# A fused convolution, attention and experts kernel: memset waits dropped, tap products and bias row on GpSimd, indices before corner weights

### What is the reference?

```python
x = x + deform_conv_attention(group_norm(x))
#   qkv = conv3x3_depthwise(x @ w_qkv + b_qkv) + b_dw          (192 channels)
#   off, mask = small convolutions of q                          (4 groups x 9 taps)
#   k, v sampled bilinearly at pixel + tap + off (4 corners), softmax over the 9 taps
t = tokens(x)
t = t + self_attention(layer_norm(t))
t = t + top2_experts(layer_norm(t))
```

### Which lines change?

The waits for all eleven memsets leave TensorE's and VectorE's start; ScalarE waits for them, and for the constants, after it has scaled x, and VectorE after the statistics. GpSimd, after its memsets, makes the product of taps and weights, the bias row's three parts and the mask of inside pixels, which VectorE made before; the semaphore that counted these steps becomes four. VectorE keeps the split of the weights into parts. `split_queries` of the first image goes ahead of the copies of the selection. In `positions` the indices are made before the fractions and the corner weights, and the first image's slots are filled there.

```diff
@@ -93,7 +93,7 @@
     eng.sem_inc(mark, 1)
 
 
-S1, S2, SLN, S3B, S3C, S3D = 13, 14, 4, 5, 3, 20
+S1, S2, SLN, S3B, S3C, S3D = 14, 14, 4, 5, 3, 20
 
 
 def build(nc, x, consts, taps, select, out):
@@ -303,6 +303,25 @@
             pool.memset(vslot[:, :, :, HD:HD + 1], 1.0).then_inc(s["zeroed"], 1)
 
 
+            pool.wait_ge(s["loaded_d"], 16)
+            by_tap = lambda a: a.rearrange("p (k m) -> p k m", m=M)
+            pool.tensor_tensor(by_tap(wt), by_tap(start_of("dw")), start_of("wqkv").unsqueeze(1).to_broadcast([P, K2, M]),
+                               ALU.mult).then_inc(s["taps_ready"], 1)
+            wb, left, b1, b2 = spare[0:96, 0:M], spare[0:96, M:2 * M], spare16[0:96, 0:M], spare16[0:96, M:2 * M]
+            chp = Chain(pool, s["steps0p"], 0)
+            chp.link(pool.tensor_tensor(wb, start_of("bias"), start_of("bias_dw"), ALU.mult))
+            chp.link(pool.tensor_copy(b1, wb))
+            chp.link(pool.tensor_tensor(left, wb, b1, ALU.subtract))
+            chp.link(pool.tensor_copy(b2, left))
+            pool.tensor_copy(wbias[0:32, :], wb[0:32]).then_inc(s["wbias_ready"], 1)
+            pool.wait_ge(s["wbias_ready"], 1)
+            pool.tensor_copy(wbias[32:64, :], left[32:64]).then_inc(s["wbias_ready"], 1)
+            pool.wait_ge(s["wbias_ready"], 2)
+            pool.tensor_tensor(wbias[64:96, :], left[64:96], b2[64:96], ALU.subtract).then_inc(s["wbias_ready"], 1)
+            pool.wait_ge(s["wbias_ready"], 3)
+            pool.tensor_copy(inside[:, :], start_of("inside")).then_inc(s["inside_ready"], 1)
+            pool.wait_ge(s["inside_ready"], 1)
+
             for b in range(B):
 
                 pool.wait_ge(s["table_written"], b * 32 + 32)
@@ -320,8 +339,6 @@
         @block.scalar
         def _(act):
             act.wait_ge(s["loaded"], 16)
-            act.wait_ge(s["loaded_c"], 16)
-            act.wait_ge(s["zeroed"], 11)
 
             def normalise(b):
 
@@ -498,7 +515,10 @@
 
 
             act.sem_inc(s["probs_ready"], 2)
-            first_steps[0](0)
+            normalise(0)
+            act.wait_ge(s["loaded_c"], 16)
+            act.wait_ge(s["zeroed"], 11)
+            deviation(0)
 
             act.wait_ge(s["wfirst_ready"], 1)
             act.activation(wparts[2][64:], wparts[0][64:], ACT.Copy).then_inc(s["wfirst_kept"], 1)
@@ -527,7 +547,6 @@
                 last.then_inc(ready, 1)
 
             pe.wait_ge(s["loaded_c"], 16)
-            pe.wait_ge(s["zeroed"], 11)
             def first_stage(b):
                 hold(pe, s["xin_ready"], b * 2 + 2, s["pe_mark"])
                 transposes(PA, xin.rearrange("p t k c -> p t (k c)"), s["x_transposed"], P)
@@ -546,14 +565,15 @@
                             if i < 2:
                                 pe.wait_ge(s[("wfirst_ready", "wsecond_ready")[i]], 1)
                             else:
-                                pe.wait_ge(s["steps0"], 1)
+                                pe.wait_ge(s["wthird_ready"], 1)
                                 pe.wait_ge(s["wfirst_kept"], 1)
                             for k in range(K2):
                                 ky, kx = k // 3, k % 3
                                 pe.matmul(bank, w[:, k, m0:m0 + P],
                                           xparts[i // 2][:, 16 * hf + ky:16 * hf + ky + 16, kx:kx + W],
                                           start=(k == 0 and i == 0), stop=False)
-                        pe.wait_ge(s["steps0"], 2)
+                        pe.wait_ge(s["wbias_ready"], 3)
+                        pe.wait_ge(s["inside_ready"], 1)
                         pe.matmul(bank, wbias[:, m0:m0 + P], inside[:, 512 * hf:512 * hf + 512], start=False, stop=True)\
                             .then_inc(s[ready], 1)
                 def table_half(part):
@@ -569,7 +589,7 @@
                 hold(pe, s["kvpad_ready"], b * 2 + 2, s["pe_mark"])
                 table_half(0)
 
-                pe.wait_ge(s["steps0"], 4)
+                pe.wait_ge(s["filters_ready"], 1)
                 hold(pe, s["q1_kept"], b * 6 + 6, s["pe_mark"])
                 hold(pe, s["qparts_ready"], b + 1, s["pe_mark"])
                 for hf in range(2):
@@ -758,7 +778,6 @@
             V = nc.vector
             dve.wait_ge(s["loaded_c"], 16)
             dve.wait_ge(s["loaded"], 16)
-            dve.wait_ge(s["zeroed"], 11)
 
 
             def statistics(b, ch):
@@ -804,25 +823,13 @@
 
                 ch = Chain(dve, s["steps0v"], 0)
                 flat = [w.rearrange("p k m -> p (k m)") for w in wparts]
-                dve.wait_ge(s["loaded_d"], 16)
-                by_tap = lambda a: a.rearrange("p (k m) -> p k m", m=M)
-                ch.link(V.tensor_tensor(by_tap(wt), by_tap(start_of("dw")), start_of("wqkv").unsqueeze(1).to_broadcast([P, K2, M]), ALU.mult))
+                dve.wait_ge(s["taps_ready"], 1)
                 V.tensor_copy(flat[0], wt).then_inc(s["wfirst_ready"], 1)
                 dve.wait_ge(s["wfirst_ready"], 1)
                 ch.link(V.scalar_tensor_tensor(wleft, wt, 1.0, flat[0], ALU.mult, ALU.subtract))
                 V.tensor_copy(flat[1], wleft).then_inc(s["wsecond_ready"], 1)
                 dve.wait_ge(s["wsecond_ready"], 1)
-                V.tensor_tensor(flat[2][0:64], wleft[0:64], flat[1][0:64], ALU.subtract).then_inc(s["steps0"], 1)
-
-                V.tensor_copy(inside[:, :], start_of("inside"))
-                wb, left, b1, b2 = spare[0:96, 0:M], spare[0:96, M:2 * M], spare16[0:96, 0:M], spare16[0:96, M:2 * M]
-                ch.link(V.tensor_tensor(wb, start_of("bias"), start_of("bias_dw"), ALU.mult))
-                ch.link(V.tensor_copy(b1, wb))
-                ch.link(V.scalar_tensor_tensor(left, wb, 1.0, b1, ALU.mult, ALU.subtract))
-                ch.link(V.tensor_copy(b2, left))
-                V.tensor_copy(wbias[0:32, :], wb[0:32])
-                V.tensor_copy(wbias[32:64, :], left[32:64])
-                V.tensor_tensor(wbias[64:96, :], left[64:96], b2[64:96], ALU.subtract).then_inc(s["steps0"], 1)
+                V.tensor_tensor(flat[2][0:64], wleft[0:64], flat[1][0:64], ALU.subtract).then_inc(s["wthird_ready"], 1)
 
             def filter_parts():
 
@@ -832,18 +839,19 @@
                 left1, left2 = spare[64:, 0:n], spare[64:, n:2 * n]
                 p1, p2, q1, q2 = (spare16[64:, i * n:i * n + n] for i in range(4))
                 flat = [w.rearrange("p k m -> p (k m)") for w in fparts]
-                dve.wait_ge(s["steps0"], 2)
+                dve.wait_ge(s["loaded_d"], 16)
+                dve.wait_ge(s["wbias_ready"], 3)
                 ch.link(V.tensor_copy(p1, one))
                 ch.link(V.tensor_copy(q1, two))
                 ch.link(V.scalar_tensor_tensor(left1, one, 1.0, p1, ALU.mult, ALU.subtract))
                 ch.link(V.scalar_tensor_tensor(left2, two, 1.0, q1, ALU.mult, ALU.subtract))
                 ch.link(V.tensor_copy(p2, left1))
                 ch.link(V.tensor_copy(q2, left2))
-                V.tensor_tensor(flat[0][64:], p1, q2, ALU.add).then_inc(s["steps0"], 1)
-                V.tensor_tensor(flat[1][64:96], left1[0:32], p2[0:32], ALU.subtract)
-                V.tensor_copy(flat[1][96:], p1[32:]).then_inc(s["steps0"], 1)
-
-                dve.wait_ge(s["steps0"], 4)
+                ch.link(V.tensor_tensor(flat[0][64:], p1, q2, ALU.add))
+                ch.link(V.tensor_tensor(flat[1][64:96], left1[0:32], p2[0:32], ALU.subtract))
+                V.tensor_copy(flat[1][96:], p1[32:]).then_inc(s["filters_ready"], 1)
+
+                dve.wait_ge(s["filters_ready"], 1)
 
             def query_tokens(b, ch):
 
@@ -865,19 +873,21 @@
                 ch.link(V.tensor_scalar(flo[:], pos[:], ROUND, -ROUND, ALU.add, ALU.add))
                 ch.link(V.tensor_tensor(rest[:], flo[:], pos[:], ALU.is_gt))
                 ch.link(V.tensor_tensor(flo[:], flo[:], rest[:], ALU.subtract))
-                ch.link(V.tensor_tensor(frac[:], pos[:], flo[:], ALU.subtract))
-                ch.link(V.tensor_scalar(rest[:], frac[:], -1.0, 1.0, ALU.mult, ALU.add))
-
-                for k, (wy, wx) in enumerate(((rest, rest), (rest, frac), (frac, rest), (frac, frac))):
-                    V.tensor_tensor(cw[:, bass.ds(b * T, T), :, k], wy[:, :, :, 0], wx[:, :, :, 1], ALU.mult)
-
                 V.scalar_tensor_tensor(
                     rowi[:], flo[:, :, :, 1], float(G),
                     cst("row0").unsqueeze(1).to_broadcast([P, T, GK]),
                     ALU.mult, ALU.add).then_inc(s["rowi_ready"], 1)
                 dve.wait_ge(s["rowi_ready"], b + 1)
-                V.scalar_tensor_tensor(idx[:, bass.ds(b * T, T), :], flo[:, :, :, 0], float(TW * G), rowi[:],
-                                       ALU.mult, ALU.add)
+                ch.link(V.scalar_tensor_tensor(idx[:, bass.ds(b * T, T), :], flo[:, :, :, 0], float(TW * G), rowi[:],
+                                               ALU.mult, ALU.add))
+                if isinstance(b, int) and b == 0:
```

(19 more changed lines are left out.)

### What does the profiler show before the change?

One profiled execution on the slowest core, in us unless ns is written; L12 is line 12 of the kernel. 1 busy time (PEld: TensorE's weight loads), 2 busy tenths in 40 slices (PEclk: granted clock), 3 DMA queues, 4 the chain that ended last, 5 costly groups with the idle time before them and its releaser, 6 DMA issues.

```text
span 1733.5 us, 10848 instructions
## 1 busy us (share of the span) xinstructions
PE 730.3 (42%) x2792; PEld 317.8 (18%) x2792; DVE 907.5 (52%) x1238; ACT 356.1 (21%) x588; POOL 1111.5 (64%) x1167
## 2 busy tenths in 40 slices
PE   3964201710164046446535544401325455007875
PEld 1522201310133022002221101201111112003212
DVE  5313354335363357754758765744457645734636
ACT  2312001200031023223022322101212231003551
POOL 2077777777777777777777777777777777730000
PEclk9885555855576556666556777555566766555895
DMA  3112121212112121111211111121111111210000
GB/s 133 56 52 83 52 82 53 82 53 80 54 51 83 53 80 54 52 53 52 60 52 53 54 53 52 53 59 52 52 52 52 53 53 51 59 29 0 0 0 6
DMA packets 47781, 93.30 MB, mean 54 GB/s; under 512 B 22784, under 2 KB 23808, under 8 KB 47488
## 3 DMA queue, kind: packets, MB, share of 16 engines
q0 software_dynamic: 36864, 75.57, 15.7%
q1 hardware_dynamic: 10880, 17.31, 2.9%
HBM read 81.28 MB, written 11.53 MB: 54 GB/s over the span
## 4 chain that ended last, share of the span: by engine, by line
POOL 60%; issue 21%; PE 10%; DVE 6%; ACT 2%; DMA 1%; POOLq 0%; DVEq 0%; ACTq 0%
POOL arena L315 59%; PE PB L678 1%; PE PC L707 1%; PE PA L657 1%; DVE arena L1002 1%; PE PA L553 1%; DVE pmax L982 1%; PE PA L520 1%; DVE arena L929 0%; DVE arena L906 0%; DVE arena L909 0%; PE PA L579 0%; PE PD L526 0%; ACT arena L454 0%; PE PE L687 0%
## 5 line engine op out<-in xcount | busy, mean ns | idle before, releaser
L315 POOL DMA_INDIRECT arena<-neighbourhoods,arena x1152 | 1099.8, 955 | 427.3 <-issue 426.7
L906 DVE TENSOR_TENSOR arena<-arena,desk 128x2304 f32<-128x2304 f32 x32 | 81.7, 2554 | 437.9 <-DMA arena<-neighbourhoods,arena 437.3
L982 DVE TENSOR_REDUCE pmax<-PA 128x1 f32<-128x512 f32 x256 | 167.2, 688 | 84.8 <-PE PA L657 83.8
L657 PE MATMUL PA<-arena 96*128 96x512 bf16 x256 | 112.8, 463 | 218.9 <-DVE pmax L982 192.3
L454 ACT ACTIVATE arena<-PC 128x512 f32<-128x512 f32 x256 | 146.3, 596 | 203.6 <-PE PC L707 202.1
L397 ACT ACTIVATE arena<-arena 128x36 f32<-128x36 f32 x32 | 7.4, 233 | 719.2 <-DVE arena L916 719.2
L520 PE MATMUL PA<-const,arena 128*64 128x128 f32 (+1 forms) x128 | 30.4, 419 | 293.1 <-DVEq L1079 194.5
L707 PE MATMUL PC<-arena 99*128 99x512 bf16 x256 | 111.8, 458 | 60.4 <-ACT arena L454 53.4
L929 DVE TENSOR_REDUCE arena<-arena 128x64 f32<-128x2304 f32 x32 | 127.9, 3998 | 1.1
L565 PE MATMUL PE<-const,arena 128*128 128x128 f32 x80 | 19.3, 388 | 192.7 <-ACT arena L350 192.7
L657 PEld LDWEIGHTS PA<-arena 96*128 96x128 bf16 x256 | 25.2, 103 | 334.2 <-issue 330.4
(11 more groups left out here) (210 smaller groups left out, 1121.1 us busy)
## 6 DMA issues: line engine op xcount, KB each, us to landing
arena<-neighbourhoods,arena POOLq DMA_INDIRECT x1152
neighbourhoods<-arena SPq DMA_DIRECT2D x8, 1280.0 KB, 5.3
arena<-taps_in SPq DMA_DIRECT2D x1, 2768.0 KB, 11.8
const<-consts_in SPq DMA_DIRECT2D x1, 1084.0 KB, 9.2
y_out<-arena SPq DMA_DIRECT2D x4, 256.0 KB, 2.7
arena<-select_in SPq DMA_DIRECT2D x1, 768.0 KB, 13.2
xt<-x_in SPq DMA_DIRECT2D x1, 0.2 KB, 7.4
```

The source lines that it names most:

```text
L315: pool.indirect_dma_start(out=nbr[:, h, j, :], out_offset=None, in_=tables[b], in_offset=bass.IndirectOffsetOnAxis(ap=slot[:, h, j:j + 1], ...
L657: pe.matmul(s_bank[i % 2], qs[0:KS, q:q + P], ks[0:KS, k:k + 512], start=True, stop=True)\
L906: ch.link(V.tensor_tensor(prod.rearrange("p (g j c) -> p g j c", g=G, c=HC), keys, qdesk.unsqueeze(2).to_broadcast([P, G, 4 * K2, HC]), AL ...
L982: V.tensor_reduce(pmax[:, i:i + 1], s_bank[i % 2], AX.X, ALU.max).then_inc(s["max_ready"], 1)
```

### How fast was the old version?

| what | value |
|---|---|
| time, median of 3 runs (lowest, highest) | 1734.49 us (1729.45 to 1736.45) |
| the profiled execution's own time | 1735.34 us |
| its span in the trace | 1733.5 us |
| busy in it: GpSimd (POOL) / VectorE (DVE) / TensorE (PE) / ScalarE (ACT) | 64% / 52% / 42% / 21% |
| chain that ended last: POOL / issue / PE / DVE | 60% / 21% / 10% / 6% |
| mean granted TensorE clock | 0.637 |
| transfers to landing: x, constants, taps, selection | 7.4, 9.2, 11.8, 13.2 us |
| GpSimd's last memset ends at | 12.40 us |
| first gather starts at | 89.01 us |

### What was expected?

GpSimd's 1152 gathers, one per 1.25 us, bound the kernel, so the change is worth what it moves the first gather: 4.0, 2.57 and 1.1 us, summed as 7.7 us. Forecast 1727 us, range 1721 to 1732.

### What happened to the run time?

Run time stayed within half a per cent, down by 0.23%.

The changed kernel takes 1728.72 us, median of 18 runs (1726.93 to 1732.25), against 1734.3 us for the kernel before (18 runs, 1729.45 to 1736.62). The ratio is 0.9977 with a 95% interval of 0.9970 to 0.9983: 4.0 us less, 2.9 to 5.2. It is an estimate from all the runs; the two medians themselves lie 5.6 us apart. Timed once more, the ratio was 0.9968 (0.9956 to 0.9980), 5.5 us less.

A forecast was written before the change was run, and what follows sets the result against it.

The forecast's parts named there:

- x's transposes start 4.0 us earlier: At the start: without the wait for the last memset, x's transposes start near 11.2 us, not 15.17; 4.0 us saved.
- the tap product's 2.57 us: Before the convolution: the product leaves VectorE, saving 2.57 us, hidden if GpSimd takes under 6 us, which was expected.
- slower vector work beside GpSimd: On VectorE: this or extra waits for the tap product could cost 1 to 2 us, outside the sum.
- the bias row's wait of 3.1 us: After the third weight part: the bias matmul's wait, 37.94 to 41.08 us, shrinks to nine matmuls, 2.0 us; 1.1 us saved.
- TensorE's lower clock: Between the convolution's first half and the store: the table's second half of transposes could run at either clock, 1 us each way.
- indices before corner weights: Ahead of the first gather: frees the slots about 3 us sooner, but worth nothing, as the table ends last.
- the strongest way to slower: Gather loop: behind more GpSimd instructions its period gets 1.5% longer, 21.6 us, for 1748 us; slower given 0.05.
- three terms: Path to the first gather: earlier transposes 4.0 us, tap product 2.57 us, bias matmul's wait 1.1 us; sum 7.7 us.

### Why the prediction came out right in time and wrong in one large term

The forecast was 1727 us, most likely within 0.5% of the time before; measured were 1728.72 us. The main cause is the earlier start. Everything but the dropped waits left the time where it was, ratio 0.9997 (0.9988 to 1.0006), with the first gather at 88.28 us; with the dropped waits added the ratio is 0.9977 (0.9970 to 0.9983). With the waits for the memsets dropped and nothing else changed, the first gather came at 85.47 us instead of 89.01, 3.54 of the whole change's 3.72 us, and the time fell by 1.6 us (0 to 3.1), which is less. What moves the first gather moves the end, because GpSimd then issues 1152 gathers in a row, one per 1.25 us, as the prediction read it from the profile; but the row itself took 1446.3 to 1452.4 us in the eight traces, and the traced execution of the kernel before was itself 1.0 us above the median, so one microsecond at the head of one trace is not always one in the time.

Point by point:

- Forecast: x's transposes start 4.0 us earlier, once the constants land. Right: 11.30 for 15.17 us, 3.87. Not seen was what the new place of ScalarE's waits does. In the kernel before, the Sqrt table loads while TensorE transposes. In the changed kernel the load stands behind two added waits and the wait for the variance, starts at 16.86 us, and takes 1.28 us of the path. Moving it ahead alone brought the first gather forward by only 0.38 us, most of that from an earlier landing of the constants, because the product on GpSimd, below, then set the path.
- Forecast: the tap product's 2.57 us leaves VectorE and is hidden if GpSimd takes under 6 us. This is the step that failed. GpSimd took 5.04 us, under the bound, and was not hidden: VectorE's next instruction that takes two operands from on-chip memory (`xleft`, the rest of x after rounding) waited until the product had ended. It took 2.42 us for 1.22, the first cast of the weights 1.71 for 1.36, and the rest of the weight work 0.2 us more; 1.8 of the 2.59 us were given back on VectorE alone. The prediction did name slower vector work beside GpSimd, at 1 to 2 us, and the size was right, but it stood as a possibility outside the sum. Four runs show that this is a wait and not a sharing. With the waits alone, no product beside it, the instruction took 1.23 us. With the table load moved ahead, it started 1.5 us sooner, took 3.68 us and ended 1.09 us after the product, 1.08 in the changed kernel. With the memset waits put back, the product met an instruction on a single element per partition, which took 3.52 us for 0.22 and ended with the product, and the first half of the convolution ended at 41.48 us, 41.47 before: the gain there was gone whole. With a memset in the product's place, the instruction took 1.40 us and the first gather came at 81.94 us, 3.35 sooner than in the changed kernel. The Trainium skill, SBUF — State Buffer, section "SBUF: two separate sides", has the port that GpSimd shares with VectorE as "an exclusive lock, not a bandwidth split", held for the whole instruction by whoever comes first; the trace agrees, as the 3.52 and 3.68 us show.
- Forecast: the bias row's wait of 3.1 us shrinks to 2.0 us of matmuls, 1.1 us saved. Nearly right: 0.87. GpSimd's bias row, stretched by the same wait, was done at 35.16 us and the mask at 36.27, 0.8 us ahead of the matmul that takes both. What set the end was TensorE: after 11.7 us without work its first 14 matmuls took 0.43 us each, where later ones of the same shape take 0.22. The offsets' last matmuls double in the same way at a granted clock of 0.50 (1.2 GHz); while these 14 run the granted clock reads 1.00, and why they were slow is not shown.
- Forecast: from there to the table's second store nothing moves but TensorE's lower clock, 1 us each way. Right for the changed kernel, 41.48 us before and 41.87 after. Between the runs it mattered more than the forecast made of it: 40.46 us with the waits alone, and 39.72 with waits and index order, where the granted clock still read 1.00 at the table's last transposes and 0.50 in the changed kernel. It swallowed the 1.7 us by which GpSimd's part brings the convolution's first half forward (37.29 against 38.96 with the waits alone).
- Forecast: indices before corner weights are worth nothing here. Right for the first gather, as the table lands at 84.15 us and the slots are filled by 78.4. Wrong for the rest: in images 1 to 3 the new order lets VectorE hold up one gather where it held up three, 0.46 us an image and 1.4 us in all, of which one later gather gives back 0.34; so it is in every trace that has the new order, the one without GpSimd's part too.
- Forecast, as the strongest way to slower: a period of the gather loop 1.5% longer. It did not come: the group's mean was 953 ns for 955.

So the sum was 7.7 us at the first gather and came to 3.72. Its three terms measured 7.3 us together; against them stand 1.4 us around the table load, 1.8 us of VectorE held up by GpSimd, and 0.5 us from there on, none of which was in the sum. That the time came so close is in part luck: the fall forecast was 7.7 us and the one measured 4.0 (2.9 to 5.2), the range of 1721 to 1732 us was wide enough for both, and about 1.0 us that was not in the sum came from the index order. 3.72 and 1.0 make 4.7 us, within the intervals of both timings (2.9 to 5.2 and 3.5 to 7.6). What GpSimd's part adds beyond the first gather is open: at the first gather it is worth next to nothing, but in time the whole was 1.8 us faster by medians than the same kernel without it, and the traces put the difference into the gather loop without a cause.

### What carries over to other kernels?

An elementwise product that is moved from VectorE to GpSimd is not free because GpSimd is idle: look at what VectorE runs in those microseconds, as one short instruction with two on-chip operands can wait for all that is left of the product. Look first for a wait that guards nothing the next work reads; dropping it was the cheap part here and carried nearly all of the gain at the first gather. When a wait is moved, look at what the instruction stream puts behind it: a table load that used to run ahead can land on the path.

### What did the runs show of the hardware that was not expected?

- A VectorE instruction on one element per partition was held for 3.3 us by a GpSimd product (3.52 for 0.22 us). How long it waited was set by what was left of the other engine's instruction, not by its own size. Beside the product of the changed kernel the reciprocal, with one operand, took its 0.17 us, and the two subtractions from PSUM their 1.53, as before. One operand alone is no safeguard: the first cast of the weights, which reads one, took 1.71 us for 1.36 beside GpSimd's bias row.
- GpSimd's product on 128x2304 fp32 took 5.04 us, VectorE's 2.56. The Trainium skill, GPSIMD Engine Reference, section 3.1, "Elementwise — side-by-side cycle accounting", states 4497 ns for 2048 columns; scaled by columns that is an estimate of 5.06 us, and the trace agrees.
- An indirect gather's issue, 0.94 us alone, is held up by the same kind of instruction: one issued 0.61 us after a VectorE subtraction of 1.22 us with two on-chip operands had started took 1.44 us, one issued 0.27 us after it 1.77. Beside a VectorE instruction of 1.23 us with one operand from PSUM the gathers kept their 0.94 us.
- Whether an activation-table load runs ahead depended on the waits written before its activation. With the variance's wait alone it ran as soon as ScalarE was free, at 15.04 us before the change and at 10.64 with the two other waits moved behind the Sqrt; with these two ahead of it as well, over since 12.40 us, it ran only when the variance was there, at 16.86 us, 1.28 us on the path. Why is not shown.
